# One pair of wavelet matrices, rounded loads from two queues, and q's rows laid in eight copies

## What was changed

All four parts of x use the same index pattern: `wav` holds one first-level matrix of 128 columns and two second-level ones of 25, and three matrices `wavA` (first, middle, last part) in place of four. VectorE adds all eight taps; before, GpSimd added two of them. Windows of x are rounded up to multiples of 16 rows (112, 128, 128 and 96 for 100, 118, 118 and 93). The weights, rotation tables, scales and bias are issued by ScalarE, each weight with a semaphore of its own. Turning, scaling and splitting of the weights, the filter products and the four norms are interleaved, and the values come after q and k. GpSimd sets its index pattern first and clears `qMh` and `qMl` after the norms. `qMh` and `qMl` are laid with one copy per head for both halves of the features (8 each) in place of one per head and half (16 each); for the first group ScalarE issues four of the eight high ones. In the first group, biases are added in its first period, and the feed-forward weights are made in three periods in place of four.

```diff
+def x_window(j):
+    lo, hi = max(0, 4 * XB * j - REACH), min(TIN, 4 * XB * (j + 1))
+    rows = -(-(hi - lo) // 16) * 16
+    first = max(0, hi - rows)
+    at = first - (4 * XB * j - XLEAD)
+    return first, rows, min(rows, XW - at), at
+XWIN = [x_window(j) for j in range(XC)]
+WAV_OF = [0, 1, 1, 2]
+WN = XW + 2 * XB
...
         @block.sync
-            load_x(0, 0)
-            for i, w in enumerate((Wk, Wq, Wv, Wu)):
-                sp.dma_start(w_raw[:, i, :, :], w.rearrange("(c p) d -> p c d", p=128)).then_inc(w_in, 16)
-            for s in range(1, GB):
+            for s in range(GB):
                 load_x(s, s)
...
             def front0():
+                sp.wait_ge(dwt_done, 1)
+                load_x(GB, 0)
                 for s in range(GB):
-                    sp.wait_ge(dwt_done, s + 1)
-                    load_x(GB + s, s)
                     sp.wait_ge(h_copied, s + 1)
                     row_h(s)
+                sp.wait_ge(dwt_done, 2)
+                load_x(GB + 1, 1)
+                sp.wait_ge(q_cleared, 2)
+                lay_high(0)
...
-            def lay_heads(dst, src, c, laid):
-                for h in range(HC):
+            def lay_heads(dst, src, laid, heads=range(HC)):
+                for h in heads:
                     rows = slice(HD * h, HD * h + HD)
-                    sp.dma_start(dst[rows, c, h % PAIR, :], src[rows, c, :]).then_inc(laid, 16)
+                    sp.dma_start(dst[rows, :, h % PAIR, :], src[rows, :, :]).then_inc(laid, 16)
             def lay_high(g):
-                for c in range(DC):
-                    sp.wait_ge(q_high, DC * g + c + 1)
-                    lay_heads(qMh, qh, c, qMh_laid)
+                sp.wait_ge(q_high, DC * g + DC)
+                lay_heads(qMh, qh, qMh_laid, range(HC if not isinstance(g, int) or g else HC // 2))
...
             def group(g, attn, front, ahead, ffn):
                 if attn:
-                    for c in range(DC):
-                        sp.wait_ge(q_low, DC * g + c + 1)
-                        lay_heads(qMl, ql, c, qMl_laid)
+                    sp.wait_ge(q_low, DC * g + DC)
+                    lay_heads(qMl, ql, qMl_laid)
+                if isinstance(g, int) and g == 0:
+                    for s in range(2, GB):
+                        sp.wait_ge(dwt_done, s + 1)
+                        load_x(GB + s, s)
+                    next_rows(0, 0)
...
         @block.tensor
             pe.wait_ge(pool_set, 2)
+            turn_weight(1)
+            turn_weight(0)
+            pe.wait_ge(wav_made, 2 * TAPS - 1)
+            for k, j in enumerate(WAV_WIN):
+                _, _, used, at = XWIN[j]
+                mm = pe.matmul(pM[0:used, 32 * k:32 * k + XT[j]], wav[0:WAV_MID[k], at:at + used],
+                               wav[0:WAV_MID[k], W2_AT[k]:W2_AT[k] + XT[j]], start=True, stop=True)
...
             def front0():
+                dwt(0, 0, pX[0])
+                dwt(0, 1, pX[1])
+                turn_weight(2)
+                pe.wait_ge(h_copied, 1)
+                y1_turn(0, pM)
+                dwt(0, 2, pX[2])
+                turn_weight(3)
+                dwt(0, 3, pX[3])
+                pe.wait_ge(h_copied, GB)
+                for s in range(1, GB):
+                    pe.wait_ge(y1_low, s)
+                    y1_turn(s, pM)
+                    keep_clock(pO, 3)
+                for i in (2, 3, 0, 1):
+                    qk(0, i, pQK0[i])
                 for s in range(GB):
+                    values(s, s, pV0[s])
...
         @block.scalar
+            load_weight(1, Wq)
+            load_weight(0, Wk)
+            load_weight(2, Wv)
+            act.dma_start(cosT[:, :, :], rope_cos.rearrange("(c p) t -> p c t", p=128)).then_inc(rope_in, 16)
+            act.dma_start(sinT[:, :, :], rope_sin.rearrange("(c p) t -> p c t", p=128)).then_inc(rope_in, 16)
+            load_weight(3, Wu)
...
+                for h in range(HC // 2, HC):
+                    rows = slice(HD * h, HD * h + HD)
+                    act.dma_start(qMh[rows, :, h % PAIR, :], qh[rows, :, :]).then_inc(qMh_laid, 16)
...
         @block.gpsimd
             def front0():
-                pool.wait_ge(c_in, 80)
-                pool.wait_ge(rope_in, 32)
+                weight_max(0)
                 for s in range(GB):
                     if s:
                         pool.wait_ge(y1_done, s)
                     power1(s)
-                for s in range(GB):
-                    add_bias(s, s, 0, False)
+                    if s == 2:
+                        weight_max(1)
+                nc.gpsimd.memset(qMh[:, :, :, :], 0.0).then_inc(q_cleared, 1)
+                nc.gpsimd.memset(qMl[:, :, :, :], 0.0).then_inc(q_cleared, 1)
```

More of the change, by code:

```diff
@@ L36 @@
 XC, XB = 4, 25
+XW = 128
+XLEAD = XW - 4 * XB
 REACH = 2 * PAD2 + PAD1
-XWIN = [(lo, min(TIN, 4 * XB * (j + 1)) - lo) for j in range(XC) for lo in [max(0, 4 * XB * j - REACH)]]
-XR = max(rows for _, rows in XWIN)
+MIDS = 2 * (XB - 1) + TAPS
 XT = [min(XB, T - XB * j) for j in range(XC)]
[L43 to L53, removed]
+def x_window(j):
[6 more added lines that the diff above has]
+WAV_OF = [0, 1, 1, 2]
+WAV_WIN = [0, 1, XC - 1]
+WAV_MID = [MIDS, MIDS, T1 - (2 * XB * (XC - 1) - PAD2)]
+W2_AT = [XW + XB, XW, XW]
+WN = XW + 2 * XB
 GB = 4
 NG = SEQS // GB
-DVE_TAPS = 6
 SCORES_AT = 5
@@ L113, in build @@
         wav = sb("wav", [128, WN])
-        wavA = sb("wavA", [128, XC, 32])
+        wavA = sb("wavA", [128, len(WAV_WIN), 32])
         w_raw = sb("w_raw", [128, 4, DC, D])
@@ L190, in build @@
         pX = [pM, pF[0], pF[1], pO]
-        c_in, rope_in, w_in = sem("c_in"), sem("rope_in"), sem("w_in")
+        pV0 = [pF[0], pF[1], pM, pF[0]]
+        pQK0 = {2: pQK[1], 3: pQK[0], 0: pQK[2], 1: pQK[3]}
+        h0_in, c_in, rope_in = sem("h0_in"), sem("c_in"), sem("rope_in")
+        w_in = [sem(f"w_in{i}") for i in range(4)]
         k0_in, k1_in, k2_in = sem("k0_in"), sem("k1_in"), sem("k2_in")
@@ L199, in build @@
         pool_set, dve_scale, wav_made = sem("pool_set"), sem("dve_scale"), sem("wav_made")
-        taps_at, wav_b_made = sem("taps_at"), sem("wav_b_made")
+        taps_at, q_cleared = sem("taps_at"), sem("q_cleared")
         wT_made, wT_copied, wavA_made, wavA_copied = sem("wT_made"), sem("wT_copied"), sem("wavA_made"), sem("wavA_copied")
@@ L226, in wait_apart @@
         def wait_apart(eng, semaphore, count):
-            eng.wait_ge(c_in, 80)
+            eng.wait_ge(h0_in, 16)
             eng.wait_ge(semaphore, count)
@@ L247, in _ @@
         def _(sp):
[L248 to L251, removed]
+            sp.dma_start(h0_b[:, :], h0.unsqueeze(0).to_broadcast([128, TAPS])).then_inc(h0_in, 16)
             def load_x(n, s):
-                for j, (first, rows) in enumerate(XWIN):
+                for j, (first, rows, _, _) in enumerate(XWIN):
                     sp.dma_start(X[0:rows, s, j, :], x[n, first:first + rows, :]).then_inc(x_in[s], 16)
@@ L334, in _ @@
             front0()
-            next_rows(0, 0)
-            sp.wait_ge(pool_set, 6)
-            lay_high(0)
             group(0, True, True, True, False)
@@ L358, in keep_clock, with turn_weight @@
                     pe.matmul(p[:, 0:128], ident[:, :], ident[:, :], start=True, stop=True)
[L361 to L364, removed]
+            def turn_weight(i):
+                pe.wait_ge(w_in[i], 16)
                 for c in range(DC):
                     for r in range(DC):
-                        mm = pe.transpose(b[:, c * D + r * 128:c * D + r * 128 + 128],
+                        mm = pe.transpose(pQK[i][:, c * D + r * 128:c * D + r * 128 + 128],
                                           w_raw[:, i, r, c * 128:c * 128 + 128], ident[:, :])
                 mm.then_inc(wT_made, 1)
[L371 to L378, removed]
+            pe.wait_ge(pool_set, 2)
+            turn_weight(1)
[5 more added lines that the diff above has]
+                               wav[0:WAV_MID[k], W2_AT[k]:W2_AT[k] + XT[j]], start=True, stop=True)
             mm.then_inc(wavA_made, 1)
-            pe.wait_ge(wavA_copied, XC)
             def three_terms(p, a, b):
@@ L393, in dwt @@
                 pe.wait_ge(x_in[s], (g + 1) * 16 * XC)
-                for j, (_, rows) in enumerate(XWIN):
-                    mm = pe.matmul(p[32 * j:32 * j + 32, 0:D], wavA[0:rows, j, :], X[0:rows, s, j, :],
+                for j, (_, _, used, _) in enumerate(XWIN):
+                    mm = pe.matmul(p[32 * j:32 * j + 32, 0:D], wavA[0:used, WAV_OF[j], :], X[0:used, s, j, :],
                                    start=True, stop=True)
@@ L414, in front0 @@
             def front0():
-                for s in range(GB):
-                    dwt(0, s, pX[s])
-                pe.wait_ge(h_copied, GB)
-                pe.wait_ge(w_low, 1)
-                for s in range(GB):
[L420 to L429, removed]
+                pe.wait_ge(wavA_copied, len(WAV_WIN))
+                dwt(0, 0, pX[0])
```

(207 more changed lines are left out.)

3 lines of the change are left out of this document (removed).

## The program it belongs to

```python
def reference(x, h0, Wq, Wk, Wv, Wu, bu, k0, k1, k2, s0, s1, s2):
    h = x                                   # (64, 375, 256)
    for _ in range(2):
        h = afb1d_low(h, h0)                # 375 -> 191 -> 99 rows
    y = layernorm(h)
    q, k, v = rope(y @ Wq.T), rope(y @ Wk.T), y @ Wv.T       # 16 heads of 16
    att = softmax(q @ k.T / sqrt(16))       # per sequence and head
    h = h + (att @ v) @ Wu.T + bu
    y = layernorm(h)
    z = concat([y, -y], axis=-1)            # weights are +1 or -1, given as booleans
    z = relu(s0 * (z @ pm1(k0))) * 2        # 512 -> 1024
    z = relu(s1 * (z @ pm1(k1))) * 2        # 1024 -> 1024
    return h + s2 * (z @ pm1(k2))           # 1024 -> 256, out (64, 99, 256)
```

## The kernel as it stood

| | before |
|---|---|
| median of three runs | 1121.7 us |
| profiled execution: time / span | 1119.34 us / 1117.6 us |
| TensorE (PE) busy | 1001.3 us, 90% |
| VectorE (DVE) busy | 685.0 us, 61% |
| ScalarE (ACT) busy | 471.6 us, 42% |
| GpSimd (POOL) busy | 255.9 us, 23% |
| chain that ended last | PE 64%, SyncE's issuing (SPq) 23%, issue 4%, DMA 4% |
| mean granted TensorE clock | 0.962 of full speed |

### Its profile

How to read it: one execution, slowest core, us unless ns; L and a number is a source line. 1 busy time by engine, 2 the same in 40 slices (tenths; PEclk the granted TensorE clock), 3 DMA queues, 4 the chain that set the end, 5 groups by cost and what they waited for, 6 DMA issues and landing times.

```text
span 1117.6 us, 30867 instructions
## 1 busy us (share of the span) xinstructions
PE 1001.3 (90%) x11238; PEld 688.9 (62%) x11238; DVE 685.0 (61%) x1612; ACT 471.6 (42%) x969; POOL 255.9 (23%) x345
## 2 busy tenths in 40 slices
PE   2421969999999999999999999999999999998998
PEld 2311746666666676766666666667666666666666
DVE  6212776666666576666666666766666666666551
ACT  0201335444444545454444444454544444444431
POOL 5021141303122140413031221303130412212000
PEclk9675879999999999999999999999999999999999
DMA  2420112121111212121212112121212121101010
GB/s 85 120 65 20 61 30 63 31 69 47 58 59 38 80 34 74 40 67 42 67 47 62 55 41 77 34 75 41 68 41 70 43 65 53 48 12 34 13 31 15
DMA packets 72079, 57.96 MB, mean 52 GB/s; under 512 B 14688, under 2 KB 72032, under 8 KB 72032
## 3 DMA queue, kind: packets, MB, share of 16 engines
q1 hardware_dynamic: 72032, 57.34, 17.0%
HBM read 31.34 MB, written 6.49 MB: 34 GB/s over the span
## 4 chain that ended last, share of the span: by engine, by line
PE 64%; SPq 23%; issue 4%; DMA 4%; DVE 2%; POOL 2%; ACT 0%; DVEq 0%; POOLq 0%; ACTq 0%
PE pF L572 27%; SPq L298 16%; PE pF L584 6%; SPq L255 4%; PE pA L489 4%; PE pO L387 4%; PE pO L515 3%; PE pF L556 3%; PE pM L387 3%; SPq L260 3%; PE pO L395 2%; PE pM L401 2%; PE pM L523 2%; PE pA L469 2%; DMA qMh<-qh 2%
## 5 line engine op out<-in xcount | busy, mean ns | idle before, releaser
L572 PE MATMUL pF<-a0h,w 128*128 128x396 f16 x1024 | 339.5, 332 | 0.0
L572 PE MATMUL pF<-a0l,w 128*128 128x396 f16 x1024 | 337.2, 329 | 0.0
L572 PEld LDWEIGHTS pF<-a0h,w 128*128 128x128 f16 x1024 | 99.2, 97 | 74.6 <-issue 11.5
L1283 POOL TENSOR_TENSOR rs<-ve,half 99x1 f32<-99x1 f32 x64 | 35.0, 547 | 435.3 <-DVE ve L1100 435.3
L572 PEld LDWEIGHTS pF<-a0l,w 128*128 128x128 f16 x1024 | 99.8, 98 | 54.2
L808 ACT ACTIVATE ET<-pA,back 99x792 f32<-99x792 f32 x128 | 110.8, 916 | 30.0 <-PE pA L492 30.0
L584 PE MATMUL pF<-w,a1h 128*99 128x256 f16 x512 | 118.5, 275 | 0.0
L584 PE MATMUL pF<-w,a1l 128*99 128x256 f16 x512 | 117.3, 272 | 0.0
L1116 DVE SCALAR_TENSOR_TENSOR a1l<-pF,a1h 128x396 f16<-128x396 f32 x128 | 72.6, 567 | 72.2 <-ACT a1h L834 70.9
L1060 DVE TENSOR_REDUCE mx<-pA 99x16 f32<-99x1584 f32 x64 | 115.1, 1798 | 0.8
L834 ACT ACTIVATE a1h<-pF 128x396 f16<-128x396 f32 x128 | 63.6, 497 | 117.2 <-PE pF L572 117.2
(11 more groups left out here) (173 smaller groups left out, 2093.4 us busy)
## 6 DMA issues: line engine op xcount, KB each, us to landing
X<-in_x_dram SPq DMA_DIRECT2D x128, 118.0 KB
X<-in_x_dram SPq DMA_DIRECT2D x64, 100.0 KB
h_prev<-h SPq DMA_DIRECT2D x64, 99.0 KB
out_dram<-ob SPq DMA_DIRECT2D x64, 99.0 KB
X<-in_x_dram SPq DMA_DIRECT2D x64, 93.0 KB
h_tok<-h_blk SPq DMA_DIRECT2D x192, 25.0 KB
qMh<-qh SPq DMA_DIRECT2D x256, 12.4 KB, 1.8
qMl<-ql SPq DMA_DIRECT2D x256, 12.4 KB, 1.8
```

The source lines that it names most:

```text
L572: mm = pe.matmul(pF[m % 2][:, 0:N], w1[:, c, m * 128:(m + 1) * 128], part[:, c, :], start=(c == 0 and part is a0h), stop=(c == C1 - 1 and ...
```

## Timing with the edit

Run time went down by 4.9%.

The changed kernel takes 1065.47 us (median of four runs, 1063.96 to 1068.61) against 1121.38 us before: 55.9 us less, a ratio of 0.9507 with a 95% interval of 0.9491 to 0.9523. The profiled execution took 1065.1 us over a span of 1063.3 us.

A forecast was written before the change was run, and what follows sets the result against it. The prediction took TensorE as busy nearly without a gap from about 140 us and the late prologue as what changes: 1121.7 us minus 59 (57 in the prologue, 2 in later groups) gives about 1063 us, range 1050 to 1078.

The forecast's parts named there:

- Late X and SyncE's queue as causes of the late scores: Prologue: last X lands only at 40.3 us; 16 copies stand behind 32 row copies, X loads and bias on SyncE's queue.
- GpSimd's settings as the third cause: Prologue: TensorE's first transpose waits 17.9 us behind GpSimd's settings, one of three causes of the late scores.
- the two totals that the prediction set for fast and slow loads: Prologue: about 1063 us; if loads in sixteens move no faster, X lands near 40 us, some 35 us saved, 1087 us.
- Scores near 46 us, 57 us earlier: End of the prologue: first scores start near 46 us instead of 103, minus 57 us.
- the norms, forecast as three at 3.5 us each behind the first: Prologue: first product and norm to 20 us, three more norms at about 3.5 us each and low part to 32.
- the 14 forecast: Prologue from 32 us: q's projections, rotation and high part to 40.5, eight copies landed at 45, scores near 46.
- 2 us in the later groups: Groups after the first: they wait 4.2 us for q's rows; half the copies may save 2 of them.
- nearly full from 140 us on: After the prologue: TensorE busy nearly without a gap from about 140 us, 99 of 100 us.
- The way to a slower kernel: Later groups: copies of both halves reach each of 15 groups 4 us later, 60 us lost, about 1123 us; slower 0.02.

## Afterwards

### Why the prediction was right in its total, and where two of its steps missed

The main cause of the gain is a shorter prologue, the part ahead of TensorE's first score matmuls. TensorE was nearly fully busy behind it (195 of the 200 us from 200 us on in the kernel before), so every microsecond by which the first scores came earlier counted nearly in full. They moved from 103.4 to 56.5 us, 46.9 us of the 54.3 us between the two spans. The largest part in it are the loads of x in multiples of 16 rows: put alone into the kernel before, they took it from 1121.4 to 1092.8 us and the first scores from 103.4 to 74.5 us. Laying q's rows in 8 copies in place of 16 on top brought 1078.8 us, moving biases and the next rows behind those copies 1072.5 us, and the rest of the change 1065.5 us.

- **Late X and SyncE's queue as causes of the late scores: right. GpSimd's settings as the third cause: not borne out.** The 16 loads of X take 8.77 us of SyncE's issue time in place of 25.4, and the last of them lands at 15.6 us in place of 40.3. The run with only the rounding undone in the changed kernel gave back 10.0 us, not the 24 us between the two totals that the prediction set for fast and slow loads (1063 and 1087). Part of that late arrival hides: the last X lands at 36.8 us there, inside GpSimd's pause ahead of the second maximum of the weights, which runs from 32.8 to 40.8 us. The 17.9 us that TensorE's first transpose waited for GpSimd's settings were beside the path: with only the loads rounded in the kernel before, that transpose waits 12.6 us for a weight instead, and the chain to the first norm runs until 18.6 us through VectorE, which adds up the filter taps. Two readings of the queue were off as well: from 40.1 us on, 20 row copies and 20 loads stood ahead of the 16 copies of q's rows, where the prediction has 32, and these copies start 0.63 us apart, of which each takes 0.59.
- **Scores near 46 us, 57 us earlier: wrong, 56.5 us and 46.9 us earlier.** The step that failed is the norms, forecast as three at 3.5 us each behind the first and done with their low part by 32 us. They were done at 42.0 us; from there to the first scores it took 14.5 us, against the 14 forecast. The fourth norm's inverse root ran only at 40.47 us, because GpSimd stood still around each reduction that finds the maximum of the weights over the partitions, and the change makes two of them where the kernel before made one. The prediction has no term for these pauses; on the chain of work they take 6.53 + 3.60 + 7.26 = 17.4 us. With the two reductions replaced by a constant the root came at 22.95 us, the first scores at 38.0 us and the total at 1048.4 us, 17.0 us lower. The same run shows the second half of the miss: without the pauses the norms are done at 26.1 us and the first scores come 11.9 us later, so the forecast's own terms were too long by 6 and 2 us. That the miss is only 10 us is luck: 18.5 us of pauses against 8 us of terms sized too long.
- **2 us in the later groups: too small, 7.4 us.** The row that the estimate rested on, 4.2 us of waits for q's rows over four groups, only counts time for which TensorE stood waiting for these copies by name. Going back to 16 copies in the changed kernel cost 6.6 us behind the first scores, and 8 copies in the kernel before (with rounded loads) saved 8.7 us there. Of the 6.6 us, 2.8 lie in the first two groups and 2.0 in the fifteenth; what in these groups waits for the copies was not isolated. TensorE was not nearly full from 140 us on, as the prediction has it, but from some 160 us on: of the 20 us from 140 on it was busy for 12.6 in the kernel before.
- **The total, 1063 us against 1065.5: near by luck, because the two misses pull against each other.** The prologue gave 10 us less than the forecast 57, the later groups 5 us more than the forecast 2.
- **The way to a slower kernel, both halves of q copied together and 4 us late in each of 15 groups: did not happen.** The copies are half as many, and in later groups TensorE shows no wait for q's high rows at all.

GpSimd's pauses can be read in the trace without an experiment. The instruction stream has a pool configuration (MODIFY_POOL_CONFIG) ahead of each reduction and again ahead of the first root behind it, in pairs (count, ns, first and last start):

```profile
L1323 POOLq MODIFY_POOL_CONFIG  x4: 11/11/11, 5.5 to 27.1; - x4
```

```profile
L1328 POOLq MODIFY_POOL_CONFIG  x4: 82/83/83, 12.9 to 33.1; - x4
```

From 5.5 us to the first reduction at 12.62 us are 7.1 us (its input was ready at 11.31 us), from 12.9 to the root at 20.94 are 8.0 us, and the second time 5.7 us (input ready 0.4 us after the configuration) and 7.4 us. The Trainium skill, "GPSIMD Engine Reference", section "2.1 Instruction dispatch", says that the first call to a freshly loaded kernel pays a load of code of approximately 6 us that no instruction of the profile shows. The trace agrees on the way to the second reduction (5.7 us from the configuration); the 7.1 us ahead of the first cannot tell, as the input was late. It shows a somewhat longer stretch on the way back to ordinary arithmetic (8.0 and 7.4 us), and shows it both times.

The kernel before had one such reduction, with pool configurations at 18.9 and 25.1 us, and its pause cost nothing visible: the reduction's input came at 24.4 us, and the roots behind it waited for the rotation tables until 40.96 us anyway. That is why the waits of before gave no warning: the pause was there, covered by a longer one. With the loads alone put into the kernel before, it came out: the reduction ran at 24.19 us and the first root, after 6.82 us of idle time that no other engine ended, at 31.39 us.

### What to carry to other kernels

When a prologue is shortened, look at what the old waits were covering: an engine's idle time that another releaser "ended" may hide a cost of its own, which becomes the new path once that releaser is early. On a queue that one engine issues for everybody, count the transfers ahead of the one that the path needs; fewer and larger copies gained 13.9 us here, and moving behind them what was not needed yet another 6.3 us. Row counts of a transfer were part of its cost: the windows padded to multiples of 16 rows moved more bytes, and the last of the first group's landed at 15.6 us in place of 36.8.

### What the runs showed of the hardware

- Loads of 100, 118, 118 and 93 rows of 1 KB ran at 59 GB/s between 10 and 20 us, with the DMA engines 0.18 busy; rounded to 112, 128, 128 and 96 rows they and the weights beside them ran at 310 GB/s in that stretch. The Trainium skill, "DMA: Bandwidth & Descriptors", section "Why a DMA increments its semaphore by 16 and not by 1", says that a transfer uses the largest number of engines up to 16 that divides the slowest dimension of both its sides. By that rule 100 rows use 10 engines, 118 rows 2, 93 rows 3, and the rounded windows all 16; the low share of 0.18 of 16 engines agrees with it.
- Issuing took longer too where the rows are no multiple of 16: 16 such loads held SyncE for 25.4 and 28.1 us in two kernels, 16 rounded ones for 7.5 and 8.8 us.
- A copy of both halves of a head (24.8 KB) cost no more issue time than one of a half (12.4 KB): 8 took 5.04 us (0.63 us each) and 16 took 10.06 us (0.63 us each).
- One reduction over partitions on GpSimd took 0.37 us; with the idle stretches on both sides the second one held that engine for 5.9 + 0.4 + 7.3 = 13.6 us. Two of them held up the changed kernel by 17.0 us.
